# A graph attention kernel: four of 216 sender columns copied on the chip by ScalarE, four fetched row by row by SyncE

## The diff under test

While the nodes are projected, TensorE now also computes the sender projection transposed, and ScalarE adds the bias and keeps it on the chip as `sT`, 64 features on the partitions by 12,544 nodes. In the attention loop four columns of a round (one in each of the chunks (0,2), (1,2), (2,1) and (2,2)) come from there: ScalarE reads 128 node numbers into registers, 16 at a time, and copies one column of `sT` for each into a tile `turned`; TensorE transposes that into PSUM, and ScalarE copies it into the chunk. The columns that are fetched row by row go from six to four in a round, and SyncE issues all of their 128 rows; ScalarE issues none. GpSimd gathers the other 208. The index columns of both kinds are loaded before the loop, 115 instead of 87. Not shown are new tiles and semaphores, the loading of the bias, and some semaphores of the kernel's end that are now shared; the logits and the exponentials now share a PSUM bank.

```diff
@@ -53,18 +53,22 @@
...
 GANG = 16
-PATTERN = [(0, 0), (0, 2), (1, 0), (1, 2), (2, 0), (2, 2)]
+PATTERN = [(0, 0), (1, 0), (1, 2), (2, 2)]
 NPICK = len(PATTERN)
 ROUND = 3
-LEAD = 3
-SHARE = 5
+LEAD = 2
+SHARE = P // GANG
 SB = (CA // B - 3) // ROUND
...
 SP_ROWS = [(ahead, j, g) for ahead, j in COMING for g in range(SHARE)]
-ACT_ROWS = [(ahead, j, g) for ahead, j in COMING for g in range(SHARE, P // GANG)]
 SP_FIRST = [(0, j, g) for j in range(LEAD) for g in range(SHARE)]
-ACT_FIRST = [(0, j, g) for j in range(LEAD) for g in range(SHARE, P // GANG)]
+COPIED = [(0, 2), (1, 2), (2, 1), (2, 2)]
+NCOPY = len(COPIED)
+COPY_LEAD = 1
+COPIES = SB * NCOPY + COPY_LEAD
+COPY_ROWS = [(ahead, j, g) for ahead, j in [divmod(COPY_LEAD + k, NCOPY) for k in range(NCOPY)] for g in range(P // GANG)]
+COPY_FIRST = [(0, j, g) for j in range(COPY_LEAD) for g in range(P // GANG)]
 BIG = 1e30
@@ -114,14 +118,27 @@
...
 
+    def copies(self, b):
+
+        if isinstance(self.s, int) and (self.s < 0 or self.chunk(b) >= CA - 2):
+            return False
+        return (self.u, b) in COPIED
+
+    def copy(self, b):
+        return self.s * NCOPY + COPIED.index((self.u, b))
+
+    def others(self, b):
+
+        return self.picks(b) + self.copies(b)
+
     def landed(self, b):
...
             return 16 * TA
-        every = sum(at[1] == b for at in PATTERN)
-        here = sum(at[1] == b and at[0] <= self.u for at in PATTERN)
+        every = sum(at[1] == b for at in PATTERN + COPIED)
+        here = sum(at[1] == b and at[0] <= self.u for at in PATTERN + COPIED)
         if isinstance(self.s, int) and self.chunk(b) >= CA - 2:
-            here += TA - TL - ((self.u, b) in PATTERN)
+            here += TA - TL - ((self.u, b) in PATTERN) - ((self.u, b) in COPIED)
         return self.s * (16 * (TA * ROUND - every)) + 16 * (TA * (self.u + 2) - here)
@@ -133,6 +150,18 @@
...
     return (Body(s, u).chunk(b) + 1) * TA - 1
+
+
+def copied_column(j):
+
+    return TA - 1 - (COPIED[j] in PATTERN)
+
+
+def copied_edges(m):
+
+    s, j = divmod(m, NCOPY)
+    u, b = COPIED[j]
+    return Body(s, u).chunk(b) * TA + copied_column(j)
 
@@ -720,33 +749,39 @@
...
+        edges = [(R["picks"], [column_of(m) for m in range(PICKS)]), (R["copied"], [copied_edges(m) for m in range(COPIES)])]
...
-            for m in range(PICKS):
-                column = A["src"][column_of(m)::RUN]
+            for tile, first in edges:
+                for m, at in enumerate(first):
+                    column = A["src"][at::RUN]
@@ -783,6 +818,11 @@
...
                 last.then_inc(pr_in_ps, 1)
+                wait(pe, t_ready, k * len(JQ))
+                for q, w in enumerate(JQ):
+                    last = nc.tensor.matmul(x_ps[0:F, q * 512:q * 512 + w * P], R["wsr"][:, 0:F],
+                                            hT[:, 4 * q:4 * q + w, :].rearrange("f j n -> f (j n)"), start=True, stop=True)
+                last.then_inc(t_in_ps, 1)
 
@@ -803,12 +844,17 @@
...
                 act.wait_ge(hT_in_ps, k + 1)
-                wait(act, pr_in_ps, k)
+                wait(act, t_in_ps, k)
                 for q, w in enumerate(JQ):
...
                     root(k + 1)
+                act.wait_ge(t_in_ps, k + 1)
+                for q, w in enumerate(JQ):
+                    at = (k * JB + 4 * q) * P
+                    nc.scalar.activation(R["sT"][:, at:at + w * P], x_ps[0:F, q * 512:q * 512 + w * P], ACT.Identity, bias=R["bias"][:, :])\
+                        .then_inc(t_ready, 1)
 
@@ -1043,7 +1094,7 @@
...
                 node = R["src"][:, b * TA:(b + 1) * TA] if first else idx[b][:, :]
-                for k in range(EARLY if first and b == 0 else 0, TA - 1 if at.picks(b) else width(c)):
+                for k in range(EARLY if first and b == 0 else 0, width(c) - at.others(b)):
                     pool.indirect_dma_start(out=se[b][:, k, :], out_offset=None, in_=D["s_proj"],
@@ -1097,7 +1148,16 @@
...
                     logits(c)
-
+                    ahead, b2 = at.after(b + 2)
+                    if not (last and b + 2 >= B) and ahead.copies(b2):
+                        m, j = ahead.copy(b2), COPIED.index((ahead.u, b2))
+                        pe.wait_ge(copied, m + 1)
+                        pe.sem_inc(pe_turn, 1)
+                        pe.wait_ge(copy_placed, m + 1)
+                        pe.sem_inc(pe_turn, 1)
+                        nc.tensor.transpose(turn_bank[:, 0:F], turned[j][:, :], R["ident"][0:F, 0:F]).then_inc(copy_turned, 1)
+
+            pe.sem_inc(copy_turned, NCOPY)
             pe.wait_ge(prepared, 1)
@@ -1136,29 +1196,28 @@
...
 
-            def registers(name):
-                return [act.alloc_register(f"{name}_{q}") for q in range(GANG)]
-
-            def fetch(s, pieces):
+            def copy(s, pieces):
 
                 for ahead, j, g in pieces:
-                    m = (s + ahead) * NPICK + j
-                    if g == SHARE and not (isinstance(m, int) and m < NPICK):
-                        act.wait_ge(placed, m + 1)
-                        act.sem_inc(act_turn, 1)
-                    rows_at = registers(f"own{'' if isinstance(s, int) else 's'}{ahead}_{j}_{g}")
-                    act.reg_load(rows_at, R["picks"][g:g + 1, bass.ds(m, 1), :].rearrange("a i q -> a (i q)"))
+                    m = (s + ahead) * NCOPY + j
+                    if g == 0:
+                        act.wait_ge(copy_turned, m + 1)
+                        act.sem_inc(copy_turn, 1)
+                    nodes = [act.alloc_register(f"copy{'' if isinstance(s, int) else 's'}{ahead}_{j}_{g}_{q}") for q in range(GANG)]
+                    act.reg_load(nodes, R["copied"][g:g + 1, bass.ds(m, 1), :].rearrange("a i q -> a (i q)"))
                     for q in range(GANG):
-                        at = act.snap(rows_at[q], donate=True, min_val=0, max_val=(NN - 1) * 4 * F)
-                        act.dma_start(fetched[j][g * GANG + q:g * GANG + q + 1, :].bitcast(u8), s_bytes[:, bass.ds(at, 4 * F)]).then_inc(fetched_in[j], 16)
+                        at = act.snap(nodes[q], donate=True, min_val=0, max_val=NN - 1)
+                        last = nc.scalar.activation(turned[j][:, g * GANG + q:g * GANG + q + 1], R["sT"][:, bass.ds(at, 1)], ACT.Copy)
+                    if g == P // GANG - 1:
+                        last.then_inc(copied, 1)
 
...
                 if at is FIRST:
-                    lots = [part(ACT_FIRST, b, B) for b in range(B)]
+                    copy_lots = [part(COPY_FIRST, b, B) for b in range(B)]
                 elif isinstance(at.s, int) and at.s == SB:
-                    lots = [[] for b in range(B)]
+                    copy_lots = [[] for b in range(B)]
                 else:
-                    lots = [part(ACT_ROWS, at.u * B + b, ROUND * B) for b in range(B)]
+                    copy_lots = [part(COPY_ROWS, at.u * B + b, ROUND * B) for b in range(B)]
                 ahead_s = 0 if at is FIRST else at.s
@@ -1167,7 +1226,7 @@
...
                         index(c + B, b)
-                    fetch(ahead_s, lots[b])
+                    copy(ahead_s, copy_lots[b])
                     if not (last and b + 1 >= B):
@@ -1190,12 +1249,18 @@
...
                         nc.scalar.activation(se[b2][:, TA - 1, :], fetched[j][:, :], ACT.Copy).then_inc(placed, 1)
+                    if not (last and b + 2 >= B) and ahead.copies(b2):
+                        j = COPIED.index((ahead.u, b2))
+                        wait(act, se_used, c)
+                        act.wait_ge(copy_turned, ahead.copy(b2) + NCOPY + 1)
+                        nc.scalar.activation(se[b2][:, copied_column(j), :], turn_bank[:, 0:F], ACT.Copy).then_inc(copy_placed, 1)
                     states = rows[b][:, 0:w, 0:H * HE].rearrange("p t (h e) -> p t h e", e=HE)
...
             act.sem_inc(placed, NPICK)
+            act.sem_inc(copy_placed, 1)
             act.wait_ge(prepared, 1)
@@ -1242,6 +1307,8 @@
...
                     dve.wait_ge(placed, at.pick(b) + (NPICK + 1))
+                if at.copies(b):
+                    dve.wait_ge(copy_placed, at.copy(b) + 2)
                 if more:
@@ -1495,6 +1562,8 @@
...
         edge_mlp(nc, R, A, D)
+        for name, shape, dt in [("sT", [F, NN], f32), ("copied", [P // GANG, COPIES, GANG], i32), ("bias", [F, 1], f32)]:
+            R[name] = ctx.enter_context(nc.sbuf_tensor(f"r_{name}", shape, dt))
         gathered0 = ctx.enter_context(nc.semaphore("agathered0"))
...
```

More of the change, by code:

```diff
@@ L722, in update_nodes @@
         sr_ready = sem("sr_ready")
+        bias_in = sem("bias_in")
+        t_in_ps = sem("t_in_ps")
+        t_ready = sem("t_ready")
         tabled = [sem(f"tabled{b}") for b in range(SR)]
@@ L727, in update_nodes @@
         s_tab = D["s_proj"].rearrange("(j p) f -> p j f", p=P)
+        edges = [(R["picks"], [column_of(m) for m in range(PICKS)]), (R["copied"], [copied_edges(m) for m in range(COPIES)])]
         @block.sync
         def _(sp):
```

(82 more changed lines are left out.)

## What the kernel has to compute

```python
def _L1_gnn_ref(x, Ws, bs, Wr, br, aw, ab, senders, receivers):
    n = x.shape[0]
    s_proj = jnp.einsum('nf,fhd->nhd', x, Ws) + bs
    r_proj = jnp.einsum('nf,fhd->nhd', x, Wr) + br
    se = s_proj[senders]
    re = r_proj[receivers]
    logits = jnp.einsum('ehd,d->eh', mish(se + re), aw) + ab[0]
    lmax = jax.ops.segment_max(logits, receivers, num_segments=n)
    ex = jnp.exp(logits - lmax[receivers])
    denom = jax.ops.segment_sum(ex, receivers, num_segments=n)
    alpha = ex / denom[receivers]
    out = jax.ops.segment_sum(alpha[..., None] * se, receivers, num_segments=n)
    return out.reshape(n, -1)
# h = max(layernorm(x), 0); x = x + _L0_gnn_ref(h, ...)
# h = max(layernorm(x), 0); x = x + _L1_gnn_ref(h, ..., src, dst)
```

## Where the time went without the edit

| | before |
|---|---|
| time, median of three runs | 5443.22 us (5441.6 to 5446.89) |
| the profiled execution's own time | 5442.07 us |
| its span | 5439.8 us |
| PE, VectorE, ScalarE, GpSimd busy | 37%, 72%, 47%, 66% |
| indirect gathers of the loop, 945 ns each (L1047) | 2,053 + 1,012 |
| single rows fetched, by SyncE and by ScalarE | 6,960 and 4,176 |

### Profiler output for the unedited kernel

One profiled execution on the slowest core, in us unless ns is written; L12 is line 12 of the kernel. 1 busy time (PEld: TensorE's weight loads), 2 busy tenths in 40 slices (PEclk: granted clock), 3 DMA queues, 4 the chain that ended last, 5 costly groups with the idle time before them and its releaser, 6 DMA issues. The chain is left out here.

```text
span 5439.8 us, 79208 instructions
## 1 busy us (share of the span) xinstructions
PE 2022.2 (37%) x13638; PEld 1308.1 (24%) x13638; DVE 3909.6 (72%) x4216; ACT 2555.2 (47%) x3324; POOL 3573.8 (66%) x3669
## 2 busy tenths in 40 slices
PE   8999999923112222222212212212212212222220
PEld 3444444412112212212212212212212212212220
DVE  6999988853577777777776777777777777777772
ACT  7999999911243343343343443443443443343440
POOL 2444430077777777777777777777777777777756
PEclk9999999955555655656555556556556556555555
DMA  8888888721333333333333333333333333333322
GB/s 215 266 261 265 263 261 267 246 49 44 81 89 89 82 84 89 85 81 89 82 84 89 79 87 89 81 85 89 79 87 90 77 89 89 79 88 89 78 67 51
DMA packets 331213, 630.53 MB, mean 116 GB/s; under 512 B 131947, under 2 KB 135556, under 8 KB 330590
## 3 DMA queue, kind: packets, MB, share of 16 engines
q1 hardware_dynamic: 204558, 501.63, 28.6%
q0 software_dynamic: 117456, 124.66, 12.9%
q10 hardware_dynamic: 8832, 1.15, 0.2%
HBM read 391.98 MB, written 235.04 MB: 115 GB/s over the span
## 5 line engine op out<-in xcount | busy, mean ns | idle before, releaser
L1047 POOL DMA_INDIRECT se<-s_proj,idx x2053 | 1939.5, 945 | 626.3 <-issue 626.3
L1079 PE MATMUL held_ps<-r_keep,ident 128*128 (+2 forms) x935 | 204.9, 361 | 3056.0 <-DVE mish L1260 3026.8
L1129 ACT ACTIVATE t<-held_ps 128x1536 f32<-128x1536 f32 x135 | 194.9, 1444 | 2225.6 <-DVE held_ps L1247 2188.2
L1047 POOL DMA_INDIRECT r_se<-s_proj,idx x1012 | 955.9, 945 | 308.9 <-issue 308.0
L1079 PEld LDWEIGHTS held_ps<-r_keep,ident 128*128 128x128 bf16 x935 | 68.3, 119 | 3146.9 <-issue 2963.3
L1088 PEld LDWEIGHTS lg_bank<-mish,scaled 128*128 128x128 f32 x4320 | 740.2, 266 | 21.6 <-DVE mish L1260 9.9
L1088 PE MATMUL lg_bank<-mish,scaled 128*128 128x96 f32 (+1 forms) x4320 | 724.0, 348 | 9.7 <-DVE mish L1260 9.7
L1224 DVE SCALAR_TENSOR_TENSOR rnew<-held_ps,rs 128x1536 f32<-128x1536 f32 x135 | 374.3, 2773 | 260.0 <-PE held_ps L1079 246.8
L1247 DVE TENSOR_TENSOR held_ps<-se,held_ps 128x1536 f32<-128x1536 f32 (+1 forms) x90 | 243.7, 2708 | 412.5 <-DMA se<-s_proj,idx 395.4
L492 DVE TENSOR_TENSOR_SCAN sums<-keepb,sums,msg 128x1024 f32<-128x1024 bf16 x201 | 472.6, 2351 | 31.3 <-DVE msg L483 27.4
L427 ACT ACTIVATE hidden<-h_ps,r_b1g 128x1024 f32<-128x1024 f32 x404 | 459.5, 1138 | 7.3 <-PE h_ps L371 7.3
(11 more groups left out here) (215 smaller groups left out, 4288.6 us busy)
## 6 DMA issues: line engine op xcount, KB each, us to landing
states<-arows SPq DMA_DIRECT2D x133, 864.0 KB
fetched<-s_proj SPq DMA_DIRECT2D x6960, 0.2 KB
edges<-in_edge_attr SPq DMA_DIRECT2D x202, 512.0 KB, 5.2
sums<-rows SPq DMA_DIRECT2D x402, 256.0 KB
rs<-sums SPq DMA_DIRECT2D x133, 768.0 KB, 5.2
fetched<-s_proj ACTq DMA_DIRECT2D x4176, 0.2 KB
keepb<-keep SPq DMA_DIRECT2D x404, 128.0 KB, 3.6
se<-s_proj,idx POOLq DMA_INDIRECT x2053
```

The source lines that it names most:

```text
L1047: pool.indirect_dma_start(out=se[b][:, k, :], out_offset=None, in_=D["s_proj"], in_offset=bass.IndirectOffsetOnAxis(ap=node[:, k:k + 1], a ...
```

## Forecast, written ahead of the run

The prediction took GpSimd's column gathers, 1.25 us each without a gap, to set the attention loop's pace. 5443 - 35 (fewer gathers) + 6 (added work before the loop) = 5414 us, range 5400 to 5530.

## Measured

New time over old: 0.9933, so faster.

| | before | after |
|---|---|---|
| time, median of four runs each, on one chip | 5444.34 us | 5409.01 us (5404.86 to 5409.32) |
| ratio, 95% interval | | 0.9933 (0.9916 to 0.9951) |
| the profiled execution's own time | 5442.07 us | 5404.86 us |
| its span | 5439.8 us | 5403.0 us |
| ScalarE, VectorE, GpSimd busy | 47%, 72%, 66% | 62%, 72%, 66% |

A forecast was written before the change was run, and what follows sets the result against it.

The forecast's parts named there:

- The strongest way to the other side: Attention loop: copies don't overlap, register loads add, so ScalarE sets a chunk of 30.7 us, about 5660 us; slower 0.25.

## Review

### Why the prediction was right

The time came out 35 us lower, by the mechanism forecast. **The main cause is that GpSimd, which issues the indirect gathers of the attention loop one behind the other without a gap, has 28 fewer to issue, at 1.25 us each: 35.0 us.** The loop's end came 35.8 us earlier, while its beginning did not move.

- *Claim: GpSimd paces the loop, so two gathers fewer in each of 14 rounds are felt in full.* Right. The time follows the number of gathered columns of a round, as long as ScalarE has room: 210 took 5443 us in the kernel before and 5444 us with only two columns copied; 208 took 5409 us; 206, with six columns copied, took 5371 us. Each step is 28 gathers and 34 to 38 us.
- *Was it that ScalarE no longer issues 32 row fetches a chunk?* No. With two copied columns and GpSimd back at 210, ScalarE issued none either and waited 12.7 us ahead of each tanh (7.4 us with four), and the kernel was as slow as before (ratio 1.0001).
- *Claim: SyncE keeps up with 57 rows a chunk, and ScalarE's 57 copies stay inside the 16.4 us a chunk that it had ahead of its tanh.* Right. SyncE fetched 64 rows in 24.85 us, 0.39 us each, so 57 take 22 us of a chunk of 29. The expected price of a copy, 0.2 to 0.25 us with its share of the register load, was too high: one group of 16 follows the other after 2.7 us, 0.17 us a copy. So ScalarE kept 7.4 us a chunk, and with every copy done twice it kept 3.9 us and the time was the same, 5406 us. A copy took 192 ns in the mean, and (1.67 - 0.19) / 15 = 0.099 us passed from one to the next. The Trainium skill, page "ScalarE: Activation LUTs", section "What ACT_TABLE_LOAD costs", gives an ACTIVATE with immediate scale and bias 186 ns and 0.833 ns for each element, and says that neighbours overlap by some 93 ns. The trace agrees for these copies.
- *Claim: 28 more index loads, matmuls and copies in the node update cost 6 us.* This term was mis-sized: it is about zero. GpSimd's first gather of projected senders came at 1344.9 us before and at 1344.6 after. SyncE's index loads end 22 us later, at 1188.5 us, but GpSimd has its run of scatters to issue there until 1344 us, and the rest runs beside it. Without this term the forecast's sum is 5443 - 35 = 5408 us, against 5409 measured.
- *The strongest way to the other side: ScalarE sets the pace at 0.32 us a copy.* Its condition wasn't met here, but the mechanism is real and near. With six copied columns ScalarE had 1.1 us a chunk left and the kernel was at its fastest; with seven, one gather fewer still, it took 1.0103 of the time before (1.0086 to 1.012): ScalarE had no wait left ahead of its tanh, VectorE waited for ScalarE's exponential, and GpSimd stood still for buffers for the first time.

A fifth and a sixth column took more of ScalarE's room than their copies, 6.3 us a chunk instead of 4.8 (28.4 copies at 0.17 us). A chunk that is 0.3 us shorter, two gathers in nine chunks, is one part. The other is ScalarE's loads of 16 node numbers into registers: with six columns 57 of 374, between 2400 and 4400 us, took 1.4 to 3.8 us instead of 1.02, 1.7 us a chunk, and all 57 began within 3.5 us of SyncE's issue of the store of the states. With seven columns such long loads came to 2.3 us a chunk, more than the 1.0 us by which that kernel's chunk was longer than with six. What stays open: that the store, or the load of `rs` that SyncE issues 0.6 us ahead of it, holds them back is read from the times alone, as no run moved either; nor does a run show whether seven columns would fit if it were moved.

### What to carry to other kernels

Where one engine issues the same operation without a gap, its count times its spacing is the time of the loop, and work moved from it to others is gained in full, until one of those has no wait left; read that wait per iteration before moving more. Here it was 7.4 us of ScalarE a chunk, of which two further columns left 1.1 us and a third overdrew the rest, and that last step turned a gain of 72 us into a loss. An edit that is meant to add cost should be seen in the count of instructions before its time is believed.

### What the runs showed of the hardware that was not expected

A copy of a single column whose address comes from a register is a short ScalarE operation: 192 ns long, 0.099 us from one to the next, while one row fetched by a small DMA took SyncE 0.39 us with its share of the register loads (64 in 24.85 us). Loading 16 registers from the chip's memory is not free beside the copies: it took 1.02 us, and shows as a gap of about 1.03 us ahead of 16 copies that take 1.67 us. That gap is there only while ScalarE has too little queued: with each copy done twice, 32 for a load, 96 copies with their three loads ran in 9.49 us, 0.099 us each and with no gap in the timeline, though a load still took 1.02 us in the median; ScalarE's room fell by 3.5 us a chunk instead of the 5.4 us that the added copies take. So ScalarE's sequencer, the part that reads registers and issues, set the 2.7 us of a group in the kernel after, not the copies.

Such a load isn't always 1.02 us. With six copied columns, between 2400 and 4400 us, 58 of ScalarE's 374 loads began within 3.5 us of SyncE's issue of the store of the states, and 57 of these took 1.4 to 3.8 us; none of the others took over 1.04 us. SyncE's own load of 16 registers, the first thing that it does after that store, took 3.5 to 4.1 us in each of 69 chunks of the kernel after, where its other loads took 1.14 us in the median.
